# A local transformer's shift by one token, sent through DRAM instead of TensorE in 11 of 12 half layers

## What was changed

The shift products and their copy go out of the eleven first half layers; the last one keeps them. Instead, once each unit's attention has been added, the SyncE queue stores its second halves in a DRAM tensor `late`, one row further down. After the last unit's store has landed, two transfers load the 512 rows of each of the two batches into `XN`. A first row of zeros per batch is written once at the start. `late` has 4 x 513 rows of 64 floats.

```diff
@@ -317,6 +317,8 @@
             for j in range(4):
                 e.dma_start(K.slots[k][1024 * j:1024 * j + 1024, :].rearrange("(t p) d -> p t d", p=128),
                             view(K.zeros, "p (t d) -> p t d", d=D)).then_inc(K.s["zero"], 16)
+        e.dma_start(K.slots["late"][:, 0:1, :].rearrange("b o c -> o b c"), view(K.zeros[0:1, 0:256], "p (b c) -> p b c", b=4)
+                    ).then_inc(K.s["zero"], 16)
         W12, W3 = moe0_weights(K)
         for x in range(E):
             e.dma_start(W12[:, x, :], d["W12T"][x]).then_inc(K.s["moe0"], 16)
@@ -1750,13 +1752,13 @@
     ROTATE, FEATURE, VALUES, SCORES = (1, 0, 2, 5), (7, 3, 1, 0), (3, 1, 6, 6), (3, 2)
     TURN_P, WEIGH, PROJECT, TURN_X, SHIFT, TURN = (6, 4), (4, 6), 6, (1, 5), 7, (1, 4)
     GATES, UP, DOWN = (4, 7, 0, 4, 6, 7), (7, 3, 5, 5, 7, 4), (7, 0)
-    BESIDE_PE = {(1, 1): (("shift", 0),), (1, 4): (("turn", 0),), (1, 5): (("turn", 1),), (2, 2): (("gates", 0),),
+    BESIDE_PE = {(1, 4): (("turn", 0),), (1, 5): (("turn", 1),), (2, 2): (("gates", 0),),
                  (2, 4): (("up", 0),), (3, 3): (("up", 1), ("up", 2)), (3, 6): (("down", 0),), (4, 1): (("turn_x", 0),),
                  (4, 3): (("gates", 1),), (5, 0): (("up", 3),), (5, 2): (("up", 4),), (5, 3): (("up", 5),),
                  (5, 4): (("down", 1),), (6, 0): (("turn_x", 1),)}
     BESIDE_DVE = {(1, 0): (("stats", 0),), (1, 1): (("norm", 0),), (3, 0): (("gate", 0),), (4, 0): (("down", 0),),
                   (5, 0): (("gate", 1),), (5, 2): (("down", 1),)}
-    BESIDE_ACT = {(1, 0): (("shift", 0),), (1, 1): (("guess", 0),), (1, 2): (("turn", 0),), (1, 3): (("turn", 1),),
+    BESIDE_ACT = {(1, 1): (("guess", 0),), (1, 2): (("turn", 0),), (1, 3): (("turn", 1),),
                   (2, 2): (("gelu", 0),), (4, 1): (("turn_x", 0),), (4, 3): (("gelu", 1),), (6, 0): (("turn_x", 1),)}
     BESIDE_POOL = {(0, 0): (("kept", 0),), (4, 1): (("tables", 0),)}
     TOTALS = dict(cleared=4, kept=16, x_normed=NT, x_turned=2 * NF, x_cols=4 * NF, tables=6 * DEPTH, qk=4 * NG, squared=4 * NG,
@@ -1764,7 +1766,8 @@
                   rotated_half=4 * NG, rotated=4 * NG, square_sums=2 * NG, q_unit=NG, k_unit=NG, by_feature=4 * NG,
                   placed=4 * NG, padded=NU, scored=2 * NG, lessened=2 * NG, exped=NG, inverses=NG, soft=NG, p_turned=2 * NG,
                   p_cols=NG, p_cols_too=NG, values_mm=4 * NU, values=4 * NU, values_shifted=16 * (2 * NU - NF),
-                  weighed=2 * NG, out_cols=2 * NG, projected=NU, attention_added=NU, shift_mm=NF, mlp_shifted=NF,
+                  weighed=2 * NG, out_cols=2 * NG, projected=NU, attention_added=NU, halves_stored=64 * (NF - 1),
+                  halves_shifted=32 * (NF - 1), last_shift=1, last_shifted=1,
                   mlp_kept=NF, mlp_rows=8 * NF, mlp_turned=2 * NF, mlp_cols=2 * NF, mlp_gated=6 * NF, mlp_up=6 * NF,
                   gelu=6 * NF, mlp_hidden=6 * NF, mlp_down=2 * NF, mlp_added=2 * NF, back=16, kept_added=2)
 
@@ -1921,7 +1924,7 @@
                 if this:
                     self.pe_beside(e, hl, w, 6)
         f, following, freed = self.NF - 1, self.next.s, self.freed
-        self.pe_shift(e, f)
+        self.pe_shift(e)
         self.pe_turn(e, f, 0)
         self.pe_turn(e, f, 1)
         after(e, freed[7])
@@ -2080,8 +2081,9 @@
         last.then_inc(s("projected"), 1)
         self.freed[k] = [s.at("attention_added", u + 1)]
 
-    def pe_shift(self, e, f):
-        s, ps, X = self.s, self.K.ps, self.K.X
+    def pe_shift(self, e):
+
+        s, ps, X, f = self.s, self.K.ps, self.K.X, self.NF - 1
         bp = f % 2
         c = slice(8 * bp, 8 * bp + 8)
         xs = view(X[:, c, 64:128], "p (b t) c -> p b t c", b=2)
@@ -2091,8 +2093,8 @@
         after(e, self.freed[k])
         e.matmul(ps[:, k, :], self.K.shiftm, X[:, c, 64:128], start=True, stop=False, skip_group_check=True)
         e.matmul(o[:, :, 1:4, :], self.K.carrym, xs[:, :, 0:3, :], start=False, stop=True,
-                 skip_group_check=True).then_inc(s("shift_mm"), 1)
-        self.freed[k] = [s.at("mlp_shifted", f + 1)]
+                 skip_group_check=True).then_inc(s("last_shift"), 1)
+        self.freed[k] = [s.at("last_shifted", 1)]
 
     def pe_turn(self, e, f, bb):
         s, k = self.s, self.TURN[bb]
@@ -2339,7 +2341,7 @@
     def v_stats(self, e, f):
         K, s, v, bp = self.K, self.s, self.K.v, f % 2
         c = slice(8 * bp, 8 * bp + 8)
-        e.wait_ge(*s.at("mlp_shifted", f + 1))
+        e.wait_ge(*(s.at("halves_shifted", 32 * (f + 1)) if f + 1 < self.NF else s.at("last_shifted", 1)))
         e.wait_ge(*s.at("mlp_kept", f + 1))
         t = [v(e.bn_stats(K.st[:, 8 * bp + i, :], K.XN[:, i, :])) for i in range(8)]
         for i in range(8):
@@ -2473,7 +2475,7 @@
                 if placed:
                     self.a_by_feature(e, g + 2, 3)
         f = self.NF - 1
-        self.a_shift(e, f)
+        self.a_shift(e)
         self.a_mlp_guess(e, f)
         self.a_turn(e, f, 0)
         self.a_turn(e, f, 1)
@@ -2570,13 +2570,12 @@
             e.activation(view(self.oT, "p c b q -> p b c q")[:, :, :, at:at + 32],
                          view(self.K.ps[:, self.WEIGH[wi], :], "p (b c q) -> p b c q", b=2, c=8), ACT.Copy).then_inc(s("out_cols"), 1)
 
-    def a_shift(self, e, f):
+    def a_shift(self, e):
         s = self.s
-        if f >= 1:
-            e.wait_ge(*s.at("mlp_turned", 2 * f))
-        e.wait_ge(*s.at("shift_mm", f + 1))
+        e.wait_ge(*s.at("mlp_turned", 2 * self.NF - 2))
+        e.wait_ge(*s.at("last_shift", 1))
         e.activation(self.K.XN[:, 0:8, 64:128], view(self.K.ps[:, self.SHIFT, :], "p (t c) -> p t c", t=8), ACT.Copy
-                     ).then_inc(s("mlp_shifted"), 1)
+                     ).then_inc(s("last_shifted"), 1)
 
     def a_turn(self, e, f, bb):
         K, s, b = self.K, self.s, 2 * (f % 2) + bb
@@ -2652,7 +2651,7 @@
                     self.p_pad(e, u + 1)
         self.p_rows(e, 0)
         self.p_kept(e, self.NF - 1)
-        e.wait_ge(*s.at("shift_mm", self.NF))
+        e.wait_ge(*s.at("last_shift", 1))
         e.wait_ge(*s.at("mlp_kept", self.NF))
         self.p_rows(e, 1)
         e.wait_ge(*s.at("projected", self.NU))
@@ -2723,6 +2722,23 @@
 
 
 
+    def store_half(self, e, u):
+
+        K, s = self.K, self.s
+        hl, l, bp, t4 = self.place(u)
+        to = K.slots["late"][2 * (hl % 2):2 * (hl % 2) + 2]
+        e.wait_ge(*s.at("attention_added", u + 1))
+        e.dma_start(to[:, 1 + 128 * t4:129 + 128 * t4, :].rearrange("b p c -> p b c"),
+                    view(K.X, "p (b t) c -> p b t c", t=4)[:, 2 * bp:2 * bp + 2, t4, 64:128]).then_inc(s("halves_stored"), 16)
+        if t4 == 3:
+            if hl:
+                e.wait_ge(*s.at("mlp_turned", 2 * hl))
+            e.wait_ge(K.s["zero"], 144)
+            e.wait_ge(*s.at("halves_stored", 64 * (hl + 1)))
+            for b in range(2):
+                e.dma_start(K.XN[:, 4 * b:4 * b + 4, 64:128], to[b, 0:512, :].rearrange("(t p) c -> p t c", p=128)
+                            ).then_inc(s("halves_shifted"), 16)
+
     def sync(self, e):
         K, s = self.K, self.s
         rows = K.kept.rearrange("(t p) d -> p t d", p=128)
@@ -2732,6 +2748,8 @@
             u, half = divmod(g, 2)
             hl, w = divmod(g, 8)
             this, last = g < self.NG, g >= 1
+            if half == 1 and 1 <= u <= self.NU - 4:
+                self.store_half(e, u - 1)
             if half == 0 and this:
                 if u >= 1:
                     e.wait_ge(*s.at("weighed", 4 * u))
@@ -2948,6 +2966,7 @@
     out = nc.dram_tensor("out_x", (B * S, D), F32, kind="ExternalOutput").ap()
     slots = {k: nc.dram_tensor(k, (B * S if k[0] == "x" else 2 * B * S, D), F32, kind="Internal").ap()
              for k in ("x0", "y0", "x3", "y3")}
+    slots["late"] = nc.dram_tensor("late", (4, S + 1, 64), F32, kind="Internal").ap()
     return d, kept, slots, out
 
 
```

More of the change, by code:

```diff
@@ L1044, in gpsimd @@
             self.p_fetch(e, x)
-        e.wait_ge(K.s["zero"], 128)
+        e.wait_ge(K.s["zero"], 144)
         for x in range(E):
@@ L1944, in pe_beside @@
                 self.pe_turn_x(e, f, n)
-            elif what == "shift":
-                self.pe_shift(e, f)
             elif what == "turn":
@@ L2865, in _ @@
                 stage.sync(e)
-            for name, count in (("first", 128), ("xw0", 128), ("delta", 16), ("later", 192), ("zero", 128), ("moe0", 256),
+            for name, count in (("first", 128), ("xw0", 128), ("delta", 16), ("later", 192), ("zero", 144), ("moe0", 256),
                                 ("xw1", 128), ("small", 128), ("l2_0", 144), ("l2_1", 144), ("l2f", 112 * DEPTH),
```

## What the kernel has to compute

```python
def shift_tokens(t):
    a, s = jnp.split(t, 2, -1)
    s = jnp.pad(s, ((0, 0), (1, 0), (0, 0)))[:, :-1]
    return jnp.concatenate([a, s], -1)
...
for i in range(DEPTH):
    x = attn_layer(shift_tokens(x), Wqkv[i], q_scale[i], k_scale[i], Wo[i]) + x
    x = ffn_layer(shift_tokens(x), ln_g[i], ln_b[i], W1[i], b1[i], W2[i], b2[i]) + x
return x
```

## Where the time went without the edit

| | us |
|---|---|
| time, median of 3 runs | 2584.84 (2583.34 to 2589.19) |
| the profiled execution's own time | 2583.2 |
| its span in the profile | 2581.4 |
| TensorE matmuls busy | 2261.0 (88%) |
| VectorE busy | 1918.4 (74%) |
| ScalarE busy | 1237.7 (48%) |
| GpSimd busy | 1172.7 (45%) |

### Profiler output for the unedited kernel

One profiled execution on the slowest core, in us unless ns is written; L12 is line 12 of the kernel. 1 busy time (PEld: TensorE's weight loads), 2 busy tenths in 40 slices (PEclk: granted clock), 3 DMA queues, 4 the chain that ended last, 5 costly groups with the idle time before them and its releaser, 6 DMA issues.

```text
span 2581.4 us, 83762 instructions
## 1 busy us (share of the span) xinstructions
PE 2261.0 (88%) x36496; PEld 1554.1 (60%) x36496; DVE 1918.4 (74%) x4237; ACT 1237.7 (48%) x2267; POOL 1172.7 (45%) x866
## 2 busy tenths in 40 slices
PE   5959868966999999999999999999999999878675
PEld 3537634443666666666767666766666666645464
DVE  4553366668998888988898989898989889456512
ACT  2424233333556556555565655655565655334231
POOL 1025410004665656565556656665656555310074
PEclk9969978977999999999999999999999999879787
DMA  7101100000111111012111211121111110220012
GB/s 240 70 18 35 48 24 1 1 12 17 36 31 35 54 38 42 24 35 65 44 31 35 64 33 31 29 65 35 40 35 31 35 40 19 51 84 6 15 34 75
DMA packets 62490, 107.07 MB, mean 41 GB/s; under 512 B 11885, under 2 KB 47123, under 8 KB 55597
## 3 DMA queue, kind: packets, MB, share of 16 engines
q1 hardware_dynamic: 57004, 93.45, 12.9%
q0 software_dynamic: 5120, 8.27, 1.5%
HBM read 42.68 MB, written 13.21 MB: 22 GB/s over the span
## 4 chain that ended last, share of the span: by engine, by line
PE 61%; DVE 15%; POOL 10%; issue 10%; ACT 2%; DMA 1%; SPq 1%; POOLq 0%; DVEq 0%; ACTq 0%
PE ps L1975 9%; PE ps L2078 5%; PE ps L2057 5%; POOL mem L2692 4%; PE ps L1984 4%; PE ps L1996 4%; PE ps L2019 4%; PE ps L2034 3%; PE ps L2137 3%; PE ps L2123 2%; PE ps L2114 2%; POOL mem L2705 2%; PE ps L1013 2%; PE ps L559 2%; PE ps L1481 2%
## 5 line engine op out<-in xcount | busy, mean ns | idle before, releaser
L2692 POOL TENSOR_TENSOR mem<-mem 128x512 f32<-128x512 f32 x384 | 572.2, 1497 | 583.8 <-DVE mem L2252 580.5
L1975 PE MATMUL ps<-mem 128*128 128x512 f32 x768 | 383.4, 612 | 3.7 <-DVE mem L2252 1.3
L2531 ACT ACTIVATE mem<-ps 128x512 f32<-128x512 f32 x384 | 221.7, 604 | 160.1 <-PE ps L1996 159.6
L2510 ACT ACTIVATE mem<-ps 128x512 f32<-128x512 f32 x384 | 220.6, 598 | 128.9 <-PE ps L1975 86.4
L2247 DVE TENSOR_TENSOR mem<-ps,mem 128x512 f32<-128x512 f32 x384 | 258.8, 674 | 23.2 <-ACT mem L2510 22.8
L2252 DVE TENSOR_TENSOR mem<-ps,mem 128x512 f32<-128x512 f32 x384 | 261.4, 681 | 0.0
L1996 PEld LDWEIGHTS ps<-mem 128*128 128x128 f32 x1536 | 185.6, 143 | 110.9 <-issue 96.7
L2057 PEld LDWEIGHTS ps<-mem 64*64 64x64 f32 x12288 | 193.4, 136 | 83.0 <-issue 81.2
L2259 DVE TENSOR_REDUCE mem<-mem 128x16 f32<-128x1024 f32 x192 | 232.2, 1209 | 0.0
L2705 POOL TENSOR_TENSOR mem<-mem 128x1024 f32<-128x1024 f32 x96 | 182.2, 1897 | 92.9 <-DVE mem L2321 92.9
L1984 PE MATMUL ps<-mem 128*128 128x512 f32 x384 | 208.0, 625 | 9.9 <-ACT mem L2520 5.4
(11 more groups left out here) (290 smaller groups left out, 4188.1 us busy)
## 6 DMA issues: line engine op xcount, KB each, us to landing
mem<-mem SPq DMA_DIRECT2D x48, 768.0 KB, 5.8
mem<-in_Wqkv SPq DMA_DIRECT2D x6, 1536.0 KB, 6.6
mem<-mem SPq DMA_DIRECT2D x36, 256.0 KB, 3.5
y<-mem SPq DMA_DIRECT2D x8, 512.0 KB, 6.1
mem<-in_W12T SPq DMA_DIRECT2D x8, 512.0 KB, 7.9
mem<-y SPq DMA_DIRECT2D x16, 256.0 KB, 4.9
mem<-in_L3W SPq DMA_DIRECT2D x16, 256.0 KB, 5.8
mem<-in_L2Wo SPq DMA_DIRECT2D x6, 512.0 KB, 7.0
```

What stands on the lines that cost most here:

```text
L1975: e.matmul(self.K.ps[:, o, :], self.columns(u, bb), self.K.l2[l % 2]["Wqkv"][:, 512 * i:512 * i + 512], start=True, stop=True, skip_group_ ...
L2531: e.activation(to, view(self.K.ps[:, self.FEATURE[i], :], "p (c q) -> p c q", c=4), ACT.Copy).then_inc(s("placed"), 1)
L2692: e.tensor_tensor(t1[:, cols], t1[:, cols], self.T2[:, cols], ALU.add).then_inc(s("rotated"), 1)
```

## Forecast, written ahead of the run

VectorE was taken to set the pace after the last projection. Removed work 0, seven rows 0, four rows 17 us less about 3 regained: 2584.8 + 14 = 2599 us, taken as 2597, range 2580 to 2611.

## Timing with the edit

New time over old: 1.0046, so close to no change.

| | us |
|---|---|
| before, median of 26 runs | 2584.32 (2569.60 to 2593.79) |
| changed, median of 26 runs | 2595.28 (2582.18 to 2605.54) |
| changed, the profiled execution's own time | 2589.64 |
| its span | 2587.9 |

The ratio is 1.0046, 95% interval 1.0033 to 1.0058: the changed kernel is slower by 11 us. The forecast was 2597 us. Single runs of either kernel spread by about 0.5% to either side, so the 11 us are a difference of many runs; the two profiled spans differ by 6.5 us.

What follows compares the result with a forecast made beforehand.

Steps and rivals of the forecast that it cites:

- The removed work: Two shift matmuls and a ScalarE copy, eleven times, ahead of TensorE's wait for VectorE: 18 us of matmuls, credited 0.
- The rival: Follow-up rival, near the turn of the rows: TensorE's clock falls in about 10 of 11 half layers; no chance given.
- Seven half layers fit into the room: Between last addition and statistics, without a weight load: store and loads take 8.0 us against 8.4 us, cost 0.
- Four half layers wait behind the weights: Ends of layers 0 to 3: store behind weight load, 12.7 us against 8.4; statistics wait 4.3 us, 17 us in all.
- About 3 us regained: Of the 17 us of waits in four rows, about 3 us expected back, leaving 14 us.
- The last 2 us: Ends of layers 0 to 3: store starts late in the weight load's flow, so 2599 us was taken as 2597.

## Looking back

### Why the prediction was right

The outcome: moving the shift of eleven half layers from TensorE to a store and two loads through DRAM made the kernel 11 us longer, 2584.3 to 2595.3 us, ratio 1.0046 (1.0033 to 1.0058). The forecast was slower, at 2597 us. The main cause is four waits of VectorE, 11.5 us in sum, for shifted rows whose store stood in the SyncE queue behind a weight load. Putting such a load ahead of the store in the seven other half layers too brought 22.6 us more waiting and 22.8 us more time. The forecast named this mechanism. That its figure is within 2 us of the measured time is in part luck: the waits were forecast 5.5 us too long, and 3 us of them were taken off as regained, which the medians do not show.

**The removed work was credited with nothing, and no gain clear of noise was measured.** The forecast argued that the 18 us of shift products stand ahead of a point where TensorE waits for VectorE's normalised rows, so that taking them out only makes that wait longer. With the shift simply taken out the kernel took 2581.15 us against 2583.63, ratio 0.9989 (0.9965 to 1.0013), which leaves room for a gain of up to 9 of the 18 us. In half layer 4 TensorE's idle time before the turn of the rows was 2.34 us before, 3.58 us with the shift taken out and 3.49 us in the changed kernel, so most of the 1.7 us of products there became idle time. With the products put back, unread, beside the DRAM path, the time stayed 11 us over before (ratio 1.0037, 1.0015 to 1.0059). The rival, that TensorE's clock falls in the hole that the products leave and that this is the loss, asked for 1.003 to 1.005 with the shift taken out and for 0.999 to 1.001 with the products put back; both lie outside what was measured.

**Seven half layers fit into the room: right, with far more to spare.** Forecast were 8.0 us for a store, its landing and two loads in series, against 8.4 us of room. The store landed in 1.6 us, not 3.5, and the loads in 2.5 us; in half layer 4 the store was issued at once after the addition, the loads 1.7 us later (1.3 us to issue both), which makes about 5.5 us in all, and the statistics waited for nothing. The rows used as the nearest size were transfers of 256 KB within SBUF; these go to DRAM and back with 64 and 128 KB, and landed sooner.

**Four half layers wait behind the weights: right in place and cause, too large in size.** Forecast was a wait of 4.3 us in each, 17 us in sum; measured were 11.5 us, 2.9 us each. In half layer 3 the store took 7.96 us (8.2 expected) and the loads 2.72 us (3.5 expected). Issues and semaphores took 1.4 us (1 expected). That makes 12.1 us against a forecast of 12.7, and the room, from the end of the last addition, was 8.8 us there, not 8.4, which leaves the 3.3 us that VectorE waited. The mis-sized terms are the loads, too large by 0.8 us, and the room, too small by 0.4 us; the time behind the weights was right within 0.2 us. With only the request for the weights moved behind the loads, the waits vanished from the trace and the time came down by 6 us (ratio 1.0020, 0.9997 to 1.0042); with the products kept, the same move took 8.6 us off (from 1.0037 to 1.0012, 0.9996 to 1.0028).

The traces, one of each kernel, put the loss in the same place. The last additions of the eleven half layers bound ten stretches of the run. The four that hold a wait are 9.2 us longer in sum in the changed kernel than before, the six others 0.5 us. With the products put back they are 11.3 us longer and 0.3 us shorter. In the three kernels without such waits the same four differ from before by between 2.3 us less and 2.9 us more, which is the noise of this reading.

The Trainium skill, "DMA: Bandwidth & Descriptors", section "Queues, rings and completion order", states that on each DMA engine the descriptors of one issuer are consumed in ring order. The traces agree: the same 64 KB store lands after 1.6 us alone and after 8.0 us behind 2 MB of weights.

**"About 3 us regained": not borne out, and not refuted.** The forecast took 3 us off the 17 us of waits, without saying where they would be regained. By the medians none were: when a load of the weights' size was put ahead of the store in all eleven half layers, the waits rose from 11.5 to 34.1 us and the time by 22.8 us more. But the intervals leave 0.7 to 1.3 us of time for each us of waiting, and the forecast's 14 of 17 is 0.8. The stretches of the traces fit that too: 9.2 us longer for 11.5 us of waits. VectorE runs without a gap from the last addition to the turn in half layer 3, so nothing of a wait is regained before the turn; what comes after it was not followed. Waits 5.5 us too large and a regain of 3 us that the medians do not show work against each other, and left the sum of 14 us within 3 us of the measured 11. The last 2 us were taken off because the store starts late in the weights' flow; in half layer 3 it landed 0.2 us sooner than the 8.2 us assumed, about 1 us over four.

**What stays open.** Taking the waits away brought back 6 us in one pair of kernels and 8.6 us in the other, not the full 11. Both kernels without the waits have medians over before (5 us and 2.4 us), yet both intervals hold 1.000. Whether the stores and loads, or the clock, cost a few us of their own was not resolved. The mean clock of every run gives a hint. It was 0.9326 before (29 runs) and 0.9284 with the weights requested last (12 runs), and over the 29 runs the time rises by about 1.8 us for each 0.001 of clock lost. By that slope, an estimate, the lower clock alone is worth 7 us, more than the 5 us left. With the load ahead of the store everywhere the mean clock was lower still, 0.9260 against 0.9345, so the price of a wait given above holds what the clock adds to it. With the shift only taken out it was 0.9317, hardly lower, so the hint is no proof.

### What to carry to other kernels

A short transfer in series with compute must be priced by what stands ahead of it in its queue at that moment, not by its size: 1.6 us became 8.0 us here. Where a bulk load has no near deadline, request it after the short ones: that alone took 6 and 9 us of the 11 off here, by the medians. Of 18 us of work taken from an engine just ahead of its wait for another engine no gain clear of noise was left (2.5 us by the medians), and waits put on the engine that sets the pace were paid nearly one to one, 22.8 us for 22.6.

### What the runs showed of the hardware that was not expected

In these traces the removed products had kept TensorE's clock up. In the windows table, the eight us around the turn of the rows (from 14 to 22 us after the last addition), columns PE, PEld, DVE, ACT, POOL busy with counts, then PEclk, DMA share and GB/s. The kernel before, half layers 2 and 4:

```profile
1050.16:1058.16 8.00, 4.42 (x29) 3.08 (x28) 7.89 (x18) 4.87 (x9) 4.11 (x4) 1.00 0.00 0
...
1322.89:1330.89 8.00, 4.07 (x25) 2.67 (x24) 7.89 (x20) 5.57 (x10) 3.82 (x3) 1.00 0.01 2
```

The changed kernel, the same half layers, neither with a wait of VectorE:

```profile
1055.49:1063.49 8.00, 5.16 (x23) 3.75 (x24) 7.89 (x20) 5.07 (x10) 3.98 (x3) 0.79 0.00 0
...
1328.64:1336.64 8.00, 5.42 (x28) 4.36 (x28) 7.89 (x18) 4.87 (x9) 4.10 (x4) 0.79 0.00 0
```

The kernel with the products kept, unread:

```profile
1058.65:1066.65 8.00, 4.41 (x29) 3.08 (x28) 7.89 (x18) 4.88 (x9) 4.11 (x4) 1.00 0.00 0
...
1336.74:1344.74 8.00, 4.06 (x26) 2.67 (x25) 7.89 (x20) 5.57 (x10) 3.84 (x3) 1.00 0.01 2
```

A mean under 1.00 means that the granted clock, 2.4 GHz otherwise, stood at 1.2 GHz for a part of the stretch. That was so in 3 of 11 half layers before, in 10 of 11 in the changed kernel, in 8 with the shift taken out, in 9 with the weights requested after the loads, and with the products kept in exactly the four in which VectorE waited; with the products kept and the weights last it was 3 again. These are counts from one trace of each kernel. In half layer 4 TensorE's idle time ahead of it was 2.34 us with the products and 3.49 us without. In half layer 3 of the changed kernel, where the turn starts at 1196.12 after 5.20 us of idle time, the first two rows hold the idle time and the turn, and the three behind them show the moment of the fall more finely:

```profile
1189.40:1195.60 6.20, 1.53 (x7) 0.63 (x5) 5.83 (x27) 2.85 (x7) 1.27 (x1) 1.00 0.00 0
1195.60:1199.20 3.60, 3.08 (x9) 1.94 (x10) 3.56 (x10) 1.60 (x4) 0.61 (x1) 0.53 0.00 0
...
1195.50:1195.75 0.25, 0.00 (x0) 0.00 (x0) 0.25 (x3) 0.25 (x2) 0.00 (x0) 0.97 0.00 0
1195.75:1196.00 0.25, 0.00 (x0) 0.00 (x0) 0.25 (x3) 0.25 (x1) 0.00 (x0) 0.50 0.00 0
1196.00:1196.25 0.25, 0.13 (x1) 0.13 (x2) 0.25 (x3) 0.21 (x1) 0.00 (x0) 0.50 0.00 0
```

So the clock was at 2.4 GHz for nearly all of the idle time and fell to 1.2 GHz about 0.4 us before the work came back; the turn ran at the lower clock (0.53 in its stretch). In half layer 4 of the same kernel the work came back after 3.49 us, at 1330.92, still at 2.4 GHz, and the clock fell only behind it, at about 1332.25 (1.00 in the quarter us before, 0.54 in the one after). The Trainium skill, "TensorE: Matmul & The Clock Gate", section "HAM oscillation", describes this pattern of a wait of TensorE followed by work at the lower clock, and the trace agrees. What the falls cost here could not be told apart from zero: with the shift taken out they came in 8 of 11 half layers and the time did not rise. They may be why the removal gave nothing at all; that was not tried by itself.

Between runs of the changed kernel, time and mean granted clock move together: the fastest took 2582.18 us at 0.934, the slowest 2605.54 us at 0.923. A single run therefore can't show a difference of half a per cent here.
